# Mean of squares in a two-block graph network: f32 transposes and a VectorE sum in place of products with a column of ones, and a new order of steps on the engines

### What is the reference?

```python
def _L0_gnn_ref(x, adj, mask, weight, w_ih, w_hh, b_ih, b_hh):
    A = (adj != 0).astype(x.dtype)
    h = x
    for l in range(weight.shape[0]):                      # 5 layers
        m = jnp.einsum('bnd,de->bne', h, weight[l])
        agg = jnp.einsum('bij,bid->bjd', A, m)
        h = _gru_cell(agg, h, w_ih, w_hh, b_ih, b_hh)     # r, z, n: 3 gates of 128
    return h * mask[..., None]

def _rmsnorm(h, w, eps=1e-6):
    var = jnp.mean(jnp.square(h), axis=-1, keepdims=True) # the mean of squares
    return h * jax.lax.rsqrt(var + eps) * w

def _L1_gnn_ref(x, adjacency, epsilon, W1, b1, rms_weight, W2, b2):
    agg = epsilon * x + jnp.einsum('bnm,bmd->bnd', adjacency, x)
    h = jnp.einsum('bnd,dh->bnh', agg, W1) + b1           # H = 512
    h = jax.nn.silu(_rmsnorm(h, rms_weight))
    return jnp.einsum('bnh,hd->bnd', h, W2) + b2

h = jnp.maximum(_layernorm(x), 0.0);  x = x + _L0_gnn_ref(h, adj, ...)
h = jnp.maximum(_layernorm(x), 0.0);  x = x + _L1_gnn_ref(h, adj, ...)
```

### What was edited?

On TensorE the four products of `gram_prod` (as weights, f32) with a column of ones become four transposes of `gram_prod` through `b_q`, nodes on the partitions. VectorE then sums each graph's 128 columns from PSUM (a new instruction), waits for that sum by a semaphore, and does the clamp on the sums in SBUF, where it did it on four PSUM columns. Nearly all entries of the two order tables differ.

```diff
 AT_LAYER = dict(
-    hidden_r_hi=3, hidden_r_lo=13, agg_of_hi=8, agg_of_lo=9, input_r=15, input_n=16, hidden_n=19, gate_z=25,
-    agg_hi=10, sigmoid_r=17, sigmoid_z=28, tanh=27, state_hi=33,
-    agg_lo=9, reset=18, add_input=19, z_state=27, mix=27, new_state=29, edges=12,
-    state_lo=17,
-    flip_hi=12, flip_lo=20,
+    hidden_r_hi=6, hidden_r_lo=10, agg_of_hi=11, agg_of_lo=12, input_r=16, input_n=18, hidden_n=20, gate_z=26,
+    agg_hi=1, sigmoid_r=5, sigmoid_z=16, tanh=15, state_hi=24,
+    agg_lo=13, reset=23, add_input=25, z_state=30, mix=33, new_state=35, edges=38,
+    state_lo=26,
+    flip_hi=24, flip_lo=26,
 )
 AT_TAIL = dict(
-    back=2, sums=26, gram=29, mean_sq=36, rows=39, chunk0=38, chunk1=44, chunk2=50, chunk3=62,
-    project0=65, project1=71, project2=76, project3=89,
+    back=0, sums=27, gram=32, mean_sq=37, rows=41, chunk0=39, chunk1=45, chunk2=51, chunk3=62,
+    project0=68, project1=77, project2=86, project3=92,
...
-    x1=2, stats1=3, seen1=4, moments1=5, sums_lo=27, gram_prod=29,
-    mean_sq_read=34, norm0=41, norm1=42, norm2=47, norm3=59, out=85, stats0=11, seen0=17, moments0=21,
-    norm0_in=39, node_lo0=51,
+    x1=0, stats1=8, seen1=9, moments1=10, sums_lo=34, gram_prod=35,
+    mean_sq_read=37, norm0=45, norm1=48, norm2=53, norm3=62, out=92, stats0=16, seen0=22, moments0=23,
+    norm0_in=40, node_lo0=55,
...
 )
...
                 if at(q, "mean_sq_read"):

                     dve.wait_ge(ms_done, m + 1)
-                    dve.tensor_scalar(mean_sq[:, :], b_q[:, 0:GRAPHS], minus_b1_norm[:, 0:1], b1_norm_eps[:, 0:1],
+                    dve.tensor_reduce(mean_sum[:, :], b_q[:, :].rearrange("p (g d) -> p g d", g=GRAPHS), AXIS.X, ALU.add)\
+                        .then_inc(ms_summed, 1)
+                    dve.wait_ge(ms_summed, m + 1)
+                    dve.tensor_scalar(mean_sq[:, :], mean_sum[:, :], minus_b1_norm[:, 0:1], b1_norm_eps[:, 0:1],
                                       ALU.max, ALU.add).then_inc(ms_ready, 1)
...
                     pe.wait_ge(gprod_ready, m + 1)
                     for g in range(GRAPHS):
-                        ins = pe.matmul(b_q[:, g:g + 1], gram_prod[:, g * P:(g + 1) * P], ones[:, 0:1],
-                                        start=True, stop=True)
+                        ins = pe.transpose(b_q[:, g * P:(g + 1) * P], gram_prod[:, g * P:(g + 1) * P], ident[:, :])
                     ins.then_inc(ms_done, 1)
```

More of the change, by code:

```diff
@@ L7 @@
 ACT = mybir.ActivationFunctionType
+AXIS = mybir.AxisListType
 F32 = mybir.dt.float32
@@ L44 @@
 AT_LAYER = dict(
-    hidden_r_hi=3, hidden_r_lo=13, agg_of_hi=8, agg_of_lo=9, input_r=15, input_n=16, hidden_n=19, gate_z=25,
-    agg_hi=10, sigmoid_r=17, sigmoid_z=28, tanh=27, state_hi=33,
-    agg_lo=9, reset=18, add_input=19, z_state=27, mix=27, new_state=29, edges=12,
-    state_lo=17,
-    flip_hi=12, flip_lo=20,
+    hidden_r_hi=6, hidden_r_lo=10, agg_of_hi=11, agg_of_lo=12, input_r=16, input_n=18, hidden_n=20, gate_z=26,
[3 more added lines that the diff above has]
+    flip_hi=24, flip_lo=26,
 )
 AT_TAIL = dict(
-    back=2, sums=26, gram=29, mean_sq=36, rows=39, chunk0=38, chunk1=44, chunk2=50, chunk3=62,
-    project0=65, project1=71, project2=76, project3=89,
-    spread1=10, spread0=29, relu1=18, sums_hi=29, copy_rows=42, sigmoid0=43, sigmoid1=48, sigmoid2=57, sigmoid3=68,
-    hi0=51, hi1=68, hi2=69, hi3=75, node_hi0=44,
-    x1=2, stats1=3, seen1=4, moments1=5, sums_lo=27, gram_prod=29,
-    mean_sq_read=34, norm0=41, norm1=42, norm2=47, norm3=59, out=85, stats0=11, seen0=17, moments0=21,
-    norm0_in=39, node_lo0=51,
[L68 to L73, removed]
+    back=0, sums=27, gram=32, mean_sq=37, rows=41, chunk0=39, chunk1=45, chunk2=51, chunk3=62,
+    project0=68, project1=77, project2=86, project3=92,
+    spread1=1, spread0=22, relu1=7, sums_hi=16, copy_rows=30, sigmoid0=32, sigmoid1=37, sigmoid2=47, sigmoid3=53,
+    hi0=40, hi1=48, hi2=60, hi3=60, node_hi0=32,
+    x1=0, stats1=8, seen1=9, moments1=10, sums_lo=34, gram_prod=35,
+    mean_sq_read=37, norm0=45, norm1=48, norm2=53, norm3=62, out=92, stats0=16, seen0=22, moments0=23,
+    norm0_in=40, node_lo0=55,
+    silu0=37, silu1=47, silu2=49, silu3=62, x1_b2=24, pow1=1, pow_ms=37, pow0=25, lo0=49,
+    lo1=52, lo2=72, lo3=75, state0=62,
+    load_adj=9, load_res=46, load_x=54, store=115, flip_first=40,
+    add_eps=13, adj_hi=32, adj_lo=55, flip_adj=59, ln1_hi=8, ln1_lo=12,
 )
@@ L194, in gnn_pair_kernel @@
         gram_prod = one("gram_prod", [COLS])
+        mean_sum = one("mean_sum", [GRAPHS])
         mean_sq = one("mean_sq", [GRAPHS])
@@ L245, in gnn_pair_kernel @@
         gram_done, gprod_ready, ms_done = sem("gram_done"), sem("gprod_ready"), sem("ms_done")
-        ms_ready, rms_ready = sem("ms_ready"), sem("rms_ready")
+        ms_summed, ms_ready, rms_ready = sem("ms_summed"), sem("ms_ready"), sem("rms_ready")
         rows_done, rows_ready = sem("rows_done"), sem("rows_ready")
```

### What does the profiler show before the change?

How to read it: one execution, slowest core, us unless ns; L and a number is a source line. 1 busy time by engine, 2 the same in 40 slices (tenths; PEclk the granted TensorE clock), 3 DMA queues, 4 the chain that set the end, 5 groups by cost and what they waited for, 6 DMA issues and landing times.

```text
span 1092.7 us, 21765 instructions
## 1 busy us (share of the span) xinstructions
PE 1022.5 (94%) x7250; PEld 568.1 (52%) x7250; DVE 959.4 (88%) x2074; ACT 797.4 (73%) x1480; POOL 789.4 (72%) x712
## 2 busy tenths in 40 slices
PE   5688999999999999999999999999999999999876
PEld 3134555555555555555555555555555555554433
DVE  5479998999999999999999999999999999997742
ACT  2256787778877878788778787787778777886642
POOL 1234877788787777787787777877877778876664
PEclk9699999999999999999999999999999999999975
DMA  5134343433433433333334433333334333332210
GB/s 127 35 64 87 73 93 79 87 79 87 80 90 81 96 89 78 81 83 78 91 82 91 96 76 87 75 79 86 86 86 96 80 84 77 87 73 54 49 30 20
DMA packets 279032, 86.07 MB, mean 79 GB/s; under 512 B 211024, under 2 KB 278736, under 8 KB 278992
## 3 DMA queue, kind: packets, MB, share of 16 engines
q1 hardware_dynamic: 278992, 85.58, 35.3%
HBM read 26.81 MB, written 8.39 MB: 32 GB/s over the span
## 4 chain that ended last, share of the span: by engine, by line
PE 54%; DVE 28%; issue 7%; ACT 5%; DMA 3%; POOL 2%; DVEq 1%; SPq 0%; POOLq 0%; ACTq 0%
PE b_g L874 30%; DVE reset_hn L727 6%; PE b_a L874 5%; PE b_q L874 5%; DVE nmix L747 4%; DVE normed L803 4%; PE b_a L885 3%; ACT b_g L550 2%; PE b_q L977 2%; PE b_p L1003 2%; DVE ln_stats L688 2%; DMA node_parts<-state_parts 2%; DVE state L753 2%; DVE x L769 2%; DVE b_a L741 2%
## 5 line engine op out<-in xcount | busy, mean ns | idle before, releaser
L874 PE MATMUL b_g<-state_parts,w_state 128*128 128x512 f16 x1152 | 330.9, 382 | 19.8 <-DVE reset_hn L727 14.7
L874 PE MATMUL b_g<-agg_parts,w_agg 128*128 128x512 f16 x960 | 265.0, 384 | 7.9 <-ACT agg_parts L542 4.8
L468 POOL TENSOR_TENSOR active<-normed,sigm 128x512 f32<-128x512 f32 x128 | 163.0, 1274 | 116.9 <-ACT sigm L589 116.9
L442 POOL TENSOR_TENSOR state_parts<-state,state_parts 128x512 f16<-128x512 f32 x160 | 185.7, 1160 | 63.0 <-ACT state_parts L561 62.9
L874 PEld LDWEIGHTS b_g<-state_parts,w_state 128*128 128x128 f16 x1152 | 105.4, 100 | 154.1 <-DVE reset_hn L727 46.5
L561 ACT ACTIVATE state_parts<-state 128x512 f16<-128x512 f32 x160 | 99.8, 624 | 106.5 <-DVE state L753 106.5
L472 POOL TENSOR_TENSOR active_parts<-active,active_parts 128x512 f16<-128x512 f32 x128 | 161.0, 1258 | 14.4 <-ACT active_parts L593 14.4
L874 PEld LDWEIGHTS b_g<-agg_parts,w_agg 128*128 128x128 f16 x960 | 91.4, 98 | 111.0 <-DVE agg_parts L721 16.1
L554 ACT ACTIVATE ncand<-npre,bih_in 128x512 f32<-128x512 f32 x160 | 114.8, 718 | 40.9 <-DVE npre L734 40.7
L874 PE MATMUL b_a<-agg_parts,w_agg 128*128 128x512 f16 x480 | 132.0, 384 | 0.0
L727 DVE SCALAR_TENSOR_TENSOR reset_hn<-b_g,hn_bias,rgate 128x512 f32<-128x512 f32 x160 | 120.0, 750 | 12.7 <-PE b_g L874 10.2
(11 more groups left out here) (114 smaller groups left out, 1682.4 us busy)
## 6 DMA issues: line engine op xcount, KB each, us to landing
xin<-in_x_dram SPq DMA_DIRECT2D x32, 256.0 KB, 3.0
adj_in<-in_adj_dram SPq DMA_DIRECT2D x32, 256.0 KB, 3.0
xres<-in_x_dram SPq DMA_DIRECT2D x32, 256.0 KB, 3.2
out_dram<-xout SPq DMA_DIRECT2D x32, 256.0 KB, 3.2
node_parts<-state_parts SPq DMA_TRANSPOSE x256, 2.4
w_in<-in_L_gnn_W_dram SPq DMA_DIRECT2D x2, 256.0 KB, 4.6
first_state_parts<-first_node_parts SPq DMA_TRANSPOSE x32, 3.5
adjT_parts<-adj_parts SPq DMA_TRANSPOSE x32, 3.1
```

The lines of the kernel that those rows point to most:

```text
L442: pool.tensor_tensor(state_parts[s][:, LO, :], state[s][:, :], state_parts[s][:, HI, :], ALU.subtract).then_inc(h_lo[s], 1)
L468: pool.tensor_tensor(active[c][:, :], normed[c][:, :], sigm[c][:, :], ALU.mult)\
L874: ins = pe.matmul(out[:, :], w[:, wp, g * P:(g + 1) * P], parts[:, ap, :], start=(first and k == 0), stop=(last and k == len(which) - 1))
```

### What were the times without the change?

| | before |
|---|---|
| median of three runs | 1090.19 us |
| the profiled execution's own time | 1094.51 us |
| its span | 1092.7 us |
| PE busy | 1022.5 us (94%) |
| weight loads (PEld) | 568.1 us (52%) |
| DVE busy | 959.4 us (88%) |
| ACT busy | 797.4 us (73%) |
| POOL busy | 789.4 us (72%) |

### What did the forecast say?

The prediction took TensorE to bound the kernel's long middle. From 1090 us it took off 12.6 us for TensorE's saving and added 4 us for idle time, giving about 1082 us, between 1073 and 1096 us.

### Did it help?

| | before | after |
|---|---|---|
| median | 1091.73 us (5 runs) | 1081.89 us (5 runs) |
| lowest to highest | 1089.64 to 1093.98 | 1081.17 to 1083.94 |
| span of the profiled execution | 1092.7 us | 1079.7 us |
| period of a group in the middle | 31.02 us | 30.79 us |

A forecast was written before the change was run, and what follows sets the result against it.

The forecast's parts named there:

- TensorE bounds the middle: From 160 to 960 us PE is busy 788.6 us; swapping products for transposes saves 0.4 us a group, 12.6 us in all.
- TensorE's own busy time was to fall to 29.9 us a group: In the middle, PE was forecast to go from 30.3 to 29.9 us busy a group, the same load as DVE.
- VectorE's extra 0.6 us a group gives back only 4 us: DVE's net addition, 20 us in all, raises PE's idle time from 0.44 to about 0.6 us a group, costing 4 us.
- 0.1 us less was forecast: VectorE's clamp, 274 ns from PSUM, was to get some 0.1 us shorter reading from SBUF.
- The rival named ahead: DVE already sets the pace through the gate chain; its 0.6 us a group lengthens the period, about 1100 us; slower: 0.17.
- The new orders keep the old pattern and count for nothing in the middle: Orders shifted for each engine: nothing counted in the middle, up to 5 us either way at the ramp and end.
- The period before, 30.8 us: Time of a group from 160 to 960 us, taken as 26 groups from 104 turned rows, four to a group.
- The total of 1082 us: Whole kernel: 1090 - 12.6 + 4, about 1082 us.
- The longer handover stays hidden behind TensorE's layer work: Between the transposes and the first chunk waiting for the clamp, TensorE has layer work that should hide the longer handover.

### Why was the prediction right in its time and wrong in three steps?

The main cause of the measured 0.8% is the new order of steps, not the new operations. With the old operations the new orders alone took 1079.1 us against 1091.3 (ratio 0.9905); with the old orders the new operations alone took 1109.2 us (ratio 1.0189). Together they took 1081.9. Within the new orders, that is 2.8 us more than the old operations need.

- **TensorE bounds the middle, so 12.6 us less on TensorE are 12.6 us less in time: wrong at the old orders.** The price was right: the products took 33.0 us and the transposes 20.0. But with the transposes in and VectorE's sum left out, the old orders took 1088.6 us, only 2.7 less, and TensorE's idle time rose from 0.44 to 0.69 us a group. A busy share of 98.6% isn't proof that an engine sets the pace: VectorE, busy 29.5 us of the 31.0, was idle 1.47 us a group without the sum and 1.47 with it, and the period grew by what it was given. At the new orders the same saving was worth 16.8 us. TensorE's own busy time was to fall to 29.9 us a group and fell to 30.36; with the sum left out, and the same work on TensorE, it was 29.93.
- **VectorE's extra 0.6 us a group gives back only 4 us: the step that failed most.** The duration was near: a sum of 691 ns, though the clamp from SBUF took 290 ns, 16 more than from PSUM, where 0.1 us less was forecast. Its cost in time was 20.6 us at the old orders and 19.6 us at the new: nearly 0.69 us times 32 groups, all of it on the path. The rival named ahead, VectorE setting the pace through the gates, TensorE waiting for `reset_hn` and an end near 1100 us, is near to what the operations do at the old orders, with 1109.2 us, but for the place of the waits: from 160 to 960 us TensorE waited for `reset_hn` 8.0 us, no more than the 8.2 before, and newly 8.6 us for `normed` and 4.4 us for the clamp.
- **The new orders keep the old pattern and count for nothing in the middle: wrong by more than the whole gain.** They were worth 12 us with the old operations and 27 with the new. The wait of VectorE for ScalarE's sigmoid of the update gate, 15.7 us from 160 to 960 us before, is gone after. But that isn't the whole of it: with the old operations the new orders left VectorE idle 1.61 us a group, where it was 1.52, and made it busy 29.08 instead of 29.50 us. The engines' orders belong together: with VectorE's order alone changed the new operations took 1155.6 us, with TensorE's alone 1139.5, with both 1093.0, with ScalarE's too 1092.0, with all five 1081.9.
- **The period before, 30.8 us, was slightly short.** It came from a count of rows taken as 26 whole groups; two markers 23 groups apart give 31.02 us. This moves no other step of the argument.
- **The total of 1082 us was right by luck: the errors cancelled.** The forecast was 12.6 us saved and 4 given back, 1082 us. In the runs the operations cost 18 us at the old orders, and the orders then bring 27.
- **The longer handover stays hidden behind TensorE's layer work: true at the new orders, but it wasn't where the cost lay.** At the old orders the first chunk waited for the clamp, 25 times from 160 to 960 us, 4.4 us in all. At the new orders no matmul waited for it in that stretch. The sum costs 19.6 us there all the same: the chain of waits runs from the transposes (0.46 us) into the sum (0.70 us) and on to VectorE's next layer step, which comes later by it.

What stays open is which entries of the tables bring the gain. Moving VectorE's first-layer split alone took that step from 956 to 681 ns and made the kernel slower, 1098.3 us. That VectorE's and TensorE's orders are needed together is shown, and that 10 us more come with GpSimd's and SyncE's, which weren't parted; that the burst of ScalarE steps ahead of the sigmoid is the cause of the old orders' loss is read from the chain of waits and not isolated by a run.

### What carries over to other kernels?

Where two engines are both over 90% busy, the busy share doesn't say which bounds, and busy plus idle time is the period for each of them. What tells is a run that gives one engine less work or more: TensorE's idle time rose from 0.44 to 0.69 us a group when it had less to do, and VectorE's stayed at 1.47 when it had more. A saving on one and a cost on the other don't cancel by their sizes. A change that comes with a new order of instructions has to be taken apart by running old operations in the new order and new operations in the old one; here the two effects had opposite signs, and the sum of the two looked like a plain small gain. In a software pipeline over several in-order engines, the orders are one object: taken over for one engine alone, the better order made the same operations 3 to 4% slower (1139.5 and 1155.6 us against 1109.2).

### What did the runs show of the hardware?

A VectorE step with two SBUF inputs and a GpSimd step that reads SBUF held each other up. In the timeline of the kernel before (start us, length us, engine, step) VectorE's split of the first layer starts inside a GpSimd step:

```profile
498.75 1.27 POOL L468 TENSOR_TENSOR active<-normed,sigm 128x512 f32<-128x512 f32 x1
499.61 0.96 DVE L707 SCALAR_TENSOR_TENSOR first_node_parts<-ln_out,first_node_parts 128x512 f16<-128x512 f32 x1
499.98 1.61 POOL L472 TENSOR_TENSOR active_parts<-active,active_parts 128x512 f16<-128x512 f32 x1
```

It ends 0.55 us after the GpSimd step has ended at 500.02, so it takes 0.96 us in place of 0.68, and the next GpSimd step takes 1.61 us in place of the 1.16 that it takes free of VectorE. With the VectorE step moved by three ticks it starts with another GpSimd step, 0.01 us apart, takes 0.68 us, and GpSimd pays:

```profile
500.27 1.81 POOL L468 TENSOR_TENSOR active<-normed,sigm 128x512 f32<-128x512 f32 x1 [0.33 <-ACT sigm L589]
500.28 0.68 DVE L707 SCALAR_TENSOR_TENSOR first_node_parts<-ln_out,first_node_parts 128x512 f16<-128x512 f32 x1
```

The Trainium skill, "SBUF — State Buffer", section "Who interferes with whom", says that a VectorE instruction with two SBUF inputs contends with a GpSimd instruction that reads SBUF, and that the issue order decides who is blocked. This case's trace agrees on the contention, with 0.96 against 0.68 us on one side and 1.81 against 1.27 on the other. On the order it agrees in the first example, where VectorE came 0.86 us later and took longer; in the second the starts are too close to tell who was first.

The same section says that on trn2 a `tensor_reduce` never contends with GpSimd. This case's trace agrees: the sum at 513.42 us of the kernel after starts inside a GpSimd step that reads SBUF (from 512.80 us), takes 0.69 us, and the GpSimd step takes its free 1.16; all 32 sums took 680 to 693 ns. They read PSUM alone, so no run here shows a `tensor_reduce` from SBUF.

Four f32 transposes of 128x128 back to back took 0.46 us of the chain, while four f32 products with one column, each two matmuls with a weight load of its own, took 0.84 us. A product with one column was not cheap here.
